# Three VectorE sums replaced by ScalarE accumulators, and the normalization chain started two heads earlier

### Which function is being tuned?

```python
B, S, E, H = (8, 2048, 1024, 16); D = E // H; WINDOW = 512

def attention(x):
    q, k, v = split_heads(x @ W_qkv + b_qkv)
    q, k = layernorm(q, q_gamma, q_beta), layernorm(k, k_gamma, k_beta)   # over D
    scores = einsum('bhqd,bhkd->bhqk', q, k) / sqrt(D)
    masked = (col > row) | (row - col >= WINDOW)
    attn = softmax(where(masked, -inf, scores))
    return merge_heads(attn @ v) @ W_out + b_out

def ffn(x):
    ms = mean(square(x), axis=-1)
    xn = x * rsqrt(ms + 1e-6)
    scale = 127.0 / clip(max(abs(xn)), 1e-5)
    xq = clip(round(xn * scale), -128, 127) / scale
    return einsum('bsd,od->bso', xq, w_int8 * weight_scale) + bias

x = _layernorm(x + attention(x))      # over E = 1024
x = _layernorm(x + ffn(x))
```

### Which lines change?

Where ScalarE squares a tile of 1024 columns for a layer norm or for the quantization, the instruction also writes the sum of the squares (`accum_out`), followed by a fence on ScalarE; VectorE's sum over the squares is left out. And a step of the chains is now queued after the first and the second head as well.

```diff
@@ -504,8 +504,7 @@
                     stage_transpose(aa, hh, mm)
                     if hh >= 2:
                         stage_av(aa, hh - 2)
-                if h >= 2:
-                    drain_chain(1)
+                drain_chain(1)
             if half == 1:
                 for hh, mm in pend:
                     stage_transpose(aa, hh, mm)
@@ -536,8 +535,10 @@
                 for eng, sem, val in pre_waits:
                     W(eng, sem, val())
                 W("scalar", "sDV", G["sqf"])
-                G["rysq"] = INC("scalar", "sAC", lambda e: e.activation(
-                    out=ry.ap(), in_=src_sb.ap(), func=AF.Square))
+                INC("scalar", "sAC", lambda e: e.activation(
+                    out=ry.ap(), in_=src_sb.ap(), func=AF.Square,
+                    accum_out=L[:, 1:2]))
+                G["rysq"] = FAC()
                 for fn in x1b_gates:
                     fn()
                 INC("vector", "sDV", lambda e: e.tensor_reduce(
@@ -545,8 +546,6 @@
 
             def t2():
                 W("vector", "sAC", G["rysq"])
-                G["sqf"] = INC("vector", "sDV", lambda e: e.tensor_reduce(
-                    out=L[:, 1:2], in_=ry.ap(), axis=AX.X, op=ALU.add))
                 OP("vector", lambda e: e.tensor_single_scalar(
                     out=L[:, 2:3], in_=L[:, 0:1], scalar=1.0 / E, op=ALU.mult))
                 OP("vector", lambda e: e.tensor_single_scalar(
@@ -578,11 +577,11 @@
             def t4():
                 W("scalar", "sDV", vAC_x1[p])
                 W("scalar", "sDV", G["sqf"])
-                G["rysq"] = INC("scalar", "sAC", lambda e: e.activation(
-                    out=ry.ap(), in_=x1b[p % 2].ap(), func=AF.Square))
+                INC("scalar", "sAC", lambda e: e.activation(
+                    out=ry.ap(), in_=x1b[p % 2].ap(), func=AF.Square,
+                    accum_out=L[:, 12:13]))
+                G["rysq"] = FAC()
                 W("vector", "sAC", G["rysq"])
-                G["sqf"] = INC("vector", "sDV", lambda e: e.tensor_reduce(
-                    out=L[:, 12:13], in_=ry.ap(), axis=AX.X, op=ALU.add))
                 OP("vector", lambda e: e.tensor_reduce(
                     out=L[:, 7:8], in_=x1b[p % 2].ap(), axis=AX.X, op=ALU.max,
                     apply_absolute_value=True))
```

### Where does the old version spend its time?

One profiled execution on the slowest core, in us unless ns is written; L12 is line 12 of the kernel. 1 busy time (PEld: TensorE's weight loads), 2 busy tenths in 40 slices (PEclk: granted clock), 3 DMA queues, 4 the chain that ended last, 5 costly groups with the idle time before them and its releaser, 6 DMA issues.

```text
span 1845.5 us, 20887 instructions; the slowest of 8 cores (1841.1 to 1845.5 us)
## 1 busy us (share of the span) xinstructions
PE 850.8 (46%) x5096; PEld 426.7 (23%) x5096; DVE 1012.8 (55%) x2001; ACT 404.8 (22%) x849; POOL 346.9 (19%) x281
## 2 busy tenths in 40 slices
PE   0135565363454546355454544545455364545521
PEld 0011222121222222122222322222122222332300
DVE  2126554737557473754737466483745738465455
ACT  0001221213222121322212222220322222222211
POOL 0000111112222121221302122120222212232200
PEclk9997666666565756657575665757567575656665
DMA  9420000000101001010000101000010000000000
GB/s 155 94 69 6 1 7 6 12 6 1 29 1 29 1 1 30 1 29 1 26 3 1 29 1 29 1 23 7 1 29 1 23 1 12 12 24 1 24 11 23
DMA packets 11806, 35.09 MB, mean 19 GB/s; under 512 B 1322, under 2 KB 1450, under 8 KB 11690
## 3 DMA queue, kind: packets, MB, share of 16 engines
q0 software_dynamic: 4480, 12.59, 4.4%
q1 hardware_dynamic: 7210, 21.17, 3.3%
HBM read 37.97 MB, written 8.39 MB: 25 GB/s over the span
## 4 chain that ended last, share of the span: by engine, by line
DVE 48%; PE 25%; issue 11%; ACT 6%; DMA 3%; POOL 2%; DVEq 2%; another core or an unknown queue 2%; ACTq 0%; POOLq 0%; SPq 0%
PE big L331 8%; PE big L820 5%; DVE probsT L196 4%; PE ptp L186 4%; PE big L850 3%; DMA rci<-w 2%; DVE fence L172 2%; DVE negC L437 2%; PE avp L476 2%; DVE zzb L349 2%; DVE lar L548 2%; DVE arena L359 2%; ACT probs L444 2%; POOL probs L450 2%; DVEq L48 2%
## 5 line engine op out<-in xcount | busy, mean ns | idle before, releaser
L450 POOL TENSOR_TENSOR probs<-probs,mask4s 128x640 bf16<-128x640 bf16 (+4 forms) x256 | 334.0, 1305 | 1236.6 <-ACT probs L444 1227.7
L186 PE MATMUL ptp<-idents,probs 128*128 128x128 bf16 x1120 | 160.1, 302 | 452.5 <-DVE probsT L196 269.1
L331 PE MATMUL big<-wqkvb,xfm 128*128 128x512 bf16 x768 | 225.8, 460 | 56.1 <-DVE vtm L714 33.0
L186 PEld LDWEIGHTS ptp<-idents,probs 128*128 128x128 bf16 x1120 | 100.2, 129 | 539.5 <-issue 539.2
L196 DVE COPY probsT<-ptp 128x640 bf16<-128x640 bf16 (+4 forms) x256 | 115.2, 450 | 87.5 <-PE ptp L186 65.5
L820 PE MATMUL big<-woutb,afm 128*128 128x512 bf16 x256 | 91.0, 519 | 120.2 <-DVE afm L196 120.2
L476 PE MATMUL avp<-vtm,probsT 128*128 128x65 bf16 x1120 | 106.4, 241 | 63.3 <-ACT araw L489 28.0
L444 ACT ACTIVATE probs<-scp,negC 128x640 bf16<-128x640 f32 (+4 forms) x128 | 93.1, 728 | 178.7 <-DVE fence L172 160.4
L331 PEld LDWEIGHTS big<-wqkvb,xfm 128*128 128x128 bf16 x768 | 85.1, 115 | 185.2 <-issue 135.8
L444 ACT ACTIVATE probs<-big,negC 128x640 bf16<-128x640 f32 (+4 forms) x128 | 93.1, 728 | 100.9 <-DVE fence L172 87.5
L356 ACT ACTIVATE sqqk<-zzb 128x1024 bf16<-128x1024 bf16 x32 | 33.8, 1056 | 357.7 <-DVE zzb L349 357.7
(11 more groups left out here) (119 smaller groups left out, 1251.3 us busy)
## 6 DMA issues: line engine op xcount, KB each, us to landing
xres<-x SPq DMA_DIRECT2D x16, 512.0 KB, 4.3
out<-x1b SPq DMA_DIRECT2D x16, 512.0 KB, 2.9
wqkvb<-wqkv POOLq DMA_DIRECT2D x1, 6144.0 KB, 43.7
rci<-w SPq DMA_DIRECT2D x16, 256.0 KB, 2.6
xbf<-x POOLq DMA_DIRECT2D x16, 256.0 KB, 3.9
woutb<-wout POOLq DMA_DIRECT2D x1, 2048.0 KB, 55.3
mask4s<-mask SPq DMA_DIRECT2D x1, 160.0 KB
idents<-ident SPq DMA_DIRECT2D x1, 32.0 KB
```

The source lines that it names most:

```text
L186: fn = lambda e, src=src, c=c: e.transpose(ptb[:, c * 128:(c + 1) * 128], src, ident.ap())
L331: OP("tensor", lambda e, l=lhs, r=rhs, ps=ps, kk=kk: e.matmul(ps, l, r, start=(kk == 0), stop=False))
L450: e.tensor_mul(pb[:, 0:w], pb[:, 0:w], mask4.ap()[:, moff:moff + w]))
```

### How long did it take before?

| | before |
|---|---|
| time, median of 3 runs | 1849.21 us (1847.12 to 1856.11) |
| time of the profiled execution | 1847.21 us |
| its span, slowest core (all cores) | 1845.5 us (1841.1 to 1845.5) |
| VectorE (DVE) busy | 1012.8 us, 55% of the span |
| TensorE (PE) busy | 850.8 us, 46% |
| ScalarE (ACT) busy | 404.8 us, 22% |
| GpSimd (POOL) busy | 346.9 us, 19% |
| granted TensorE clock, mean | 0.661 of full speed |
| chain that ended last | DVE 48%, PE 25%, issue 11%, ACT 6% |

### What did the forecast say?

VectorE was taken to bound the attention halves: 4.0 + 1.6 - 0.3 - 1.6 = 3.7 us a round, 52 us in fourteen rounds, plus 3 us in the last rounds, less 2 to 3 for imperfect overlap: 1797 us, between 1772 and 1828.

### Did it help?

Faster: a run takes 3.4% less time than it did.

The changed kernel takes 1785.82 us (median of 8 runs, 1783.8 to 1787.01) against 1847.16 us (1846.69 to 1856.11, 8 runs): ratio 0.966, 95% interval 0.9646 to 0.9673, or 61 us less. The forecast was 1797 us.

The account below looks back on a forecast made before the run.

Parts of the forecast that it names:

- Each sum is worth 1.32 us, 4.0 us a round: Attention halves: three sums per token tile leave VectorE's queue, each 1.22 us plus 0.1 us gap, saving 4.0 us a round.
- Early steps gain 1.6 us a round and lose 1.6: Two chain steps fill 1.6 of 2.65 us idle early in the half; heads 11 and 12 then wait for TensorE, losing 1.6.
- The fence lengthens one wait by 0.3 us a round: The maximum behind one dropped sum inherits its 2.05 us wait for the squares, longer by ScalarE's fence and gap, 0.3 us.
- The last rounds, with chains alone, keep 3 us: In the last rounds, without attention, a few sums keep perhaps 0.9 us each, 3 us more gain.
- The strongest rival: All three sums stop for squares, 2.05 + 0.3 us each; early steps recover nothing: 2.6 us more in 14 rounds, 1886 us; chance of slower 0.05.

### Why was the prediction right, and which of its steps were not?

The direction and the range were right, 1797 us forecast in 1772 to 1828 and 1785.82 measured. Of the parts that made up the sum, two were wrong by 20 us and more, one too high and one too low; that the total came within 11 us is partly luck.

**Main cause.** In the attention halves VectorE for the most part sets the pace, and the change takes time from it in two ways: three sums of 1.22 us per token tile leave its queue, and two chain steps move into time in which it idled. The sums moved to ScalarE alone brought 28 us (ratio 0.9847), the chain started two heads earlier alone 21 us (0.9886), and both together 61 us (0.966). The sums are worth more than their 28 us: moved alone they bring 54 to 57 us when two small products behind them are rewritten, and as these stand the kernel gives half of that away in contention with GpSimd. The 12 us beyond 28 + 21 are of the size of the contention that the early start removes.

**"Each sum is worth 1.32 us, 4.0 us a round."** The forecast took the price of a sum as the gain of leaving it out. The price was about right (about 55 us for all the sums, the last rounds included, where 54 to 57 were measured without the contention), but a term was missing: what stands behind the sum. Behind the sum over the squares, VectorE multiplies and subtracts two tiles of one number per partition. Such an operation took 0.16 us in the kernel before; with the sums moved alone it took up to 1.40 us, and in the trace every long one ends within 0.02 us of the end of a mask multiplication on GpSimd. The sum itself does not show this: it ran for 1.22 us beside a multiplication that takes 1.39 and covered most of it. Without the sum the product arrives while GpSimd works and stands until it ends. The time of VectorE can be added up from the profile: the two sums cost 39.0 + 19.5 us and 13.9 + 31.4 us of idle time before them, the two products 5.3 + 5.1, and the idle time before the maximum and before the first small operation was 1.8 + 3.4; 119.4 us. With the sums moved alone what is left is 38.1 + 15.5 us of idle time and 20.5 + 16.8 us of products, 90.9 us. The difference is 28.5 us, and 28.2 were measured (26.1 between the two profiled spans). With the products written to read one tile each and take the rest as per-partition scalars, at otherwise the same order, 25 to 29 us came back; the same edit in the kernel before made it 0.24% slower, so it is the meeting with GpSimd that costs, and not the operation.

The Trainium skill, page "SBUF — State Buffer", section "Who interferes with whom", says that a VectorE instruction with two SBUF inputs contends with a GpSimd instruction that reads SBUF, and that a `tensor_reduce` on trn2 never contends. The same page of the Trainium skill, section "Summary: rules for kernel authors", says that in the first case the second one to issue fully blocks until the first finishes. The traces agree: 1.39 us instead of 0.16 with two inputs when the multiplication had started 0.01 us before, 0.27 with one input, and 1.22 us for each of the sums.

**"Early steps gain 1.6 us a round and lose 1.6."** The forecast let the two early steps fill 1.6 of the 2.65 us that VectorE idled at the start of the first half, and lose as much in the second, whose last heads then run at TensorE's pace: nothing in all. Wrong: the gain was counted too low and the loss too high. In one round of the kernel with the early start alone, VectorE's busy time in the first half rose by 8.59 us, but the half by only 6.63; with the 0.1 us gaps of seven more instructions 2.7 us went into idle time, all of the 2.65 us of idle time and not 1.6. In the second half VectorE lost 8.30 us of work, 8.8 with gaps, and the half became shorter by 7.95: TensorE's pace took back 0.85 us, and not 1.6. That is 1.3 us for the round (1.2 in the mean of ten rounds), and ten rounds were shorter by 1.66 us in the mean; the other half microsecond lies in the stretch of products between the attention tiles and was not followed up.

**Why the two help each other.** In the first half the early start puts the products right behind the second head, where the first mask multiplication has just ended. In the changed kernel, on GpSimd and on VectorE:

```profile
1050.53 1.39 POOL L450 TENSOR_TENSOR probs<-probs,mask4s 128x640 bf16<-128x640 bf16 x1 [44.42 <-ACT probs L444]
1052.54 0.16 DVE L553 TENSOR_TENSOR lar<-lar 128x1 f32<-128x1 f32 x1
```

The multiplication ended at 1051.92, before the product started. So the first half is free of the stall in all rounds but the first with a chain, and the second keeps it, with 0.90 to 1.23 us beyond the shortest time in each round but one. The stall fell from 27 us with the sums moved alone to 15 us in the changed kernel. That this makes the surplus shows in the two halves of a round taken together (means of ten rounds on eight cores). They took 59.10 us in the kernel before, and the early start alone took 1.15 us off. With the sums moved it took off 2.13 (57.54 to 55.41), but with the products rewritten as well only 1.10 (55.71 to 54.61). Without the stall the two parts simply add; with it the early start brings 1.0 us a round more, by estimate 14 us in the fourteen rounds that have both attention and a chain. Taking the rest of the stall away too brought the changed kernel from 0.966 to 0.9605.

**"The fence lengthens one wait by 0.3 us a round."** About right. The wait for the squares grew from 31.4 to 38.1 us in 16 tiles with the sums moved alone, 0.42 us each; the fence that the forecast counted takes 0.20 us, and reading the accumulator, which it left open, is an instruction of its own of 0.19 us ahead of it. With the early start as well it was 33.3 us.

**"The last rounds, with chains alone, keep 3 us."** Too low. Behind the last attention tile there is no mask multiplication, and seven sums stand in line (two tiles with two, three with one): 111.4 us became 103.7, 1.1 us for each. With the early start alone the stretch stayed at 111.4.

**The strongest rival** was that all three sums stop for the squares as one did, 2.35 us each, and the kernel ends at 1886 us. The trace refutes it: before the first small operation behind the other two, VectorE waited 24.6 us in 32 cases in the changed kernel, 0.77 us each, and 15.5 us, 0.48 each, with the sums moved alone; before the sums themselves it had waited 13.9 us.

### What carries over to other kernels?

Before taking an operation off a busy engine, look at what the engine does next and which other engine is at work at that moment: a stretch of work that needs nothing shared can cover a conflict, and the saving then goes to the conflict. Look in the trace for tiny operations with two lengths, and compare the end of the long ones with the ends on the neighbouring engine; for a tiny operation an operand passed as a per-partition scalar avoided it here. And when steps are moved, add up each stretch by itself: moving steps from a stretch that still has a bottleneck elsewhere to one with idle slots is worth the idle time that they fill, less what the other stretch's pace takes back.

### What was not expected of the hardware?

- A VectorE operation on 128x1 numbers with two tile inputs took 0.16 us, or stood up to 1.40 us, until GpSimd's multiplication of two 128x640 tiles ended; the one-input form with two per-partition scalars took 0.27 us inside such a multiplication. The kernel before shows it already, in the wide spread of its other small products: 0.16 to 1.10 us.
- The same wait stands in three wide operations of the chains, and two of these (L620 and L628) read one tile only. In the kernel before:

```profile
L646 DVE TENSOR_TENSOR hb<-hb,x1b 128x1024 f32<-128x1024 f32 x16 | 32.4, 2025 | 1.7
...
L620 DVE CAST rci<-ry 128x1024 int16<-128x1024 f32 x16 | 24.6, 1537 | 1.7
L628 DVE TENSOR_SCALAR re<-ry 128x1024 bf16<-128x1024 f32 x16 | 24.4, 1522 | 1.7
```

  The seven executions that meet no mask multiplication take 1.23 us (L646) and 0.69 us (L620, L628). The other 41 take up to 2.23 and 1.87 us, and all of them end 1.08 us (L646) or 0.55 us (L620, L628) after the end of a multiplication. That is 39.5 us beyond the shortest times, more than the 27 us above, and 39.7 us in the changed kernel; no run took it away, so what it costs the kernel is not shown.
- An activation with `accum_out` shows as two instructions: the squares, 1057 ns with it and without it, and a read of the accumulator, 186 ns.
